# Three gathers a block in the first layer of a graph network, with sums in four row groups

**Trace summary.** How to read it: one execution, slowest core, us unless ns; L and a number is a source line. 1 busy time by engine, 2 the same in 40 slices (tenths; PEclk the granted TensorE clock), 3 DMA queues, 4 the chain that set the end, 5 groups by cost and what they waited for, 6 DMA issues and landing times.

```text
span 1202.2 us, 30432 instructions
## 1 busy us (share of the span) xinstructions
PE 849.3 (71%) x9310; PEld 783.0 (65%) x9408; DVE 1036.2 (86%) x2798; ACT 1067.9 (89%) x2780; POOL 869.7 (72%) x1133
## 2 busy tenths in 40 slices
PE   1589999999999999999899972444444444444444
PEld 1478999999989898888889861433333434334333
DVE  7899999989989989899988735888888888888886
ACT  2589999999999999999999945888888988889896
POOL 4777777777777777777777418777777777777771
PEclk9799999999999999999999995555555555555555
DMA  6346666666666666676666434888888889888894
GB/s 207 119 118 194 210 213 192 214 196 203 196 198 193 214 189 210 183 202 199 196 211 189 147 132 165 257 268 277 259 277 267 262 275 266 274 274 261 264 277 184
DMA packets 82230, 259.38 MB, mean 216 GB/s; under 512 B 19986, under 2 KB 20356, under 8 KB 82116
## 3 DMA queue, kind: packets, MB, share of 16 engines
q1 hardware_dynamic: 58948, 210.86, 55.4%
q0 software_dynamic: 22400, 46.91, 14.1%
q10 hardware_dynamic: 768, 0.20, 0.1%
HBM read 152.93 MB, written 104.37 MB: 214 GB/s over the span
## 4 chain that ended last, share of the span: by engine, by line
POOL 37%; issue 23%; ACT 19%; PE 7%; DVE 7%; DMA 4%; POOLq 2%; ACTq 0%; DVEq 0%
POOL X L694 30%; ACT work L804 11%; DMA X<-in_x,IDX 3%; ACT area L814 3%; ACT area L819 3%; PE p_O L984 2%; PE p_O L996 2%; POOL work L647 2%; POOL work L631 2%; POOL work L651 2%; PE p_T L959 1%; DVE ST L1419 1%; DVE area L1481 1%; ACT sd L776 1%; POOL factor L667 1%
## 5 line engine op out<-in xcount | busy, mean ns | idle before, releaser
L804 ACT ACTIVATE work<-X,shift,scale 128x128 f32<-128x128 f32 x1329 | 550.2, 518 | 2.0 <-DVE shift L1456 1.8
L694 POOL DMA_INDIRECT X<-in_x,IDX x392 | 389.2, 993 | 130.4 <-issue 97.3
L1419 DVE BATCH_NORM_STATS2 ST<-X 128x6 f32<-128x256 f32 x1176 | 409.4, 415 | 39.0 <-DMA X<-in_x,IDX 36.9
L1047 PE MATMUL p_O<-work 32*128 32x128 f32 x1984 | 205.4, 435 | 222.3 <-POOL work L635 138.8
L694 POOL DMA_INDIRECT X<-x_table,IDX x294 | 286.5, 975 | 93.2 <-issue 91.1
L1047 PEld LDWEIGHTS p_O<-work 32*128 32x128 f32 x1984 | 178.0, 323 | 242.8 <-issue 188.1
L804 ACT ACTIVATE p_O<-X,shift,scale 128x128 f32<-128x128 f32 x496 | 201.2, 444 | 25.4 <-DVE area L1503 23.1
L984 PE MATMUL p_O<-wnT,area 128*128 128x128 f32 x1568 | 217.6, 282 | 4.6 <-DVE area L1481 4.4
L996 PEld LDWEIGHTS p_O<-wsT,area 128*128 128x128 f32 x1568 | 206.8, 192 | 7.4
L996 PE MATMUL p_O<-wsT,area 128*128 128x128 f32 x1568 | 207.5, 275 | 5.2
L984 PEld LDWEIGHTS p_O<-wnT,area 128*128 128x128 f32 x1568 | 191.5, 192 | 7.3 <-DVE area L1481 7.2
(11 more groups left out here) (175 smaller groups left out, 1114.7 us busy)
## 6 DMA issues: line engine op xcount, KB each, us to landing
x_table<-area SPq DMA_DIRECT2D x98, 528.0 KB
X<-x_table SPq DMA_DIRECT2D x98, 528.0 KB
X<-in_x SPq DMA_DIRECT2D x98, 512.0 KB, 4.3
out_x<-area SPq DMA_DIRECT2D x98, 512.0 KB, 5.8
X<-in_x,IDX POOLq DMA_INDIRECT x392
X<-x_table,IDX POOLq DMA_INDIRECT x294
moved<-held SPq DMA_DIRECT2D x32, 12.2 KB
es<-in_src SPq DMA_DIRECT2D x1, 488.5 KB, 3.6
```

Source lines behind the costliest of these rows:

```text
L694: nc.gpsimd.indirect_dma_start(got(s)[:, k, 0:w], None, table, bass.IndirectOffsetOnAxis(ap=IDX[:, s, k:k + 1], axis=0)).then_inc(gathered ...
L804: last = nc.scalar.activation(o, row(l, s, r), ACT.Relu, bias=shift[:, s, r:r + 1], scale=scale[:, s, r:r + 1])
L1047: ends[half] = nc.tensor.matmul(outs1[p][g][:, c], SEL[1][q, p, part_of, :], H[1][q, p, draw, :], start=False, stop=(half == 1 and part_of ...
L1419: last = V.bn_stats(ST[:, s, r:r + 2, :].rearrange("p r k -> p (r k)"), pair.rearrange("p r c -> p c r"))
```

**Old kernel.**

| | before |
|---|---|
| time, median of 3 (lowest, highest) | 1205.93 us (1204.67, 1206.37) |
| the profiled execution: its own time, its span | 1204.19 us, 1202.2 us |
| ScalarE (ACT) busy | 1067.9 us, 89% |
| VectorE (DVE) busy | 1036.2 us, 86% |
| GpSimd (POOL) busy | 869.7 us, 72% |
| TensorE (PE) busy | 849.3 us, 71% |
| granted TensorE clock, 100 to 700 us | 1.00 of 2.4 GHz |
| granted TensorE clock, 730 us to the end | 0.50 |
| bytes moved | 259.38 MB in 82,230 packets |

**Computes.**

```
h = relu(layernorm(x))
x = x + h @ Ws.T + bs + segment_sum(h[dst] @ Wn.T + bn, src) / count(src)   # first layer
h = relu(layernorm(x))
deg = segment_sum(1, dst);  dis = deg ** -0.5
x = x + relu(segment_sum(h[src] * dis[src] * dis[dst], dst))                # second layer
```

**Change tried.** The first layer gathers three times a block, as the second did, and both layers use one set of tables. A gather serves 32 slots of each of four tiles; the first two hold the first 32 links of the eight tiles, and the third is shared by tile q and tile q + 4, whose links are filled in from its two ends (in the code DL row 2 and 3 select for either tile). VectorE spreads each group's codes by a mask over 4 x 128 columns into one of two buffers, and four matmuls with a mask matrix put them in place. The link factors of the second layer are spread and placed in the same way during the first, one group of blocks a step at steps 82 to 88. The eight transposed tiles lie two to a bank in four banks, and the sums run in four row groups, one bank each; the counts lie behind them in the fourth bank and are read after the eviction. The products use four banks in turn where there were five. An odd eleventh row's statistics are taken by an instruction that reads the row twice.

```diff
-PAIRS = BT // 2
-ROWS = BT + PAIRS
+QUADS = 4
+PARTS = 4
 DRAWS = 3
-ROWS1 = BT + DRAWS
+ROWS = BT + DRAWS
-BANKS = 5
...
-        p_T = [ps(f"p_T{g}", [P, GT * P]) for g in range(2)]
-        p_O = [ps(f"p_O{k}", [P, GT * P]) for k in range(BANKS)]
-        p_c = ps("p_c", [P, 512])
+        p_T = ps("p_T", [P, QUADS, 512])
+        p_O = [ps(f"p_O{k}", [P, GT * P]) for k in range(4)]
...
-            return p_O[(2 * off + g) % BANKS]
+            return p_O[2 * (off % 2) + g]
...
-                for k in range((PAIRS, DRAWS)[l]):
+                for k in range(DRAWS):
                     nc.gpsimd.indirect_dma_start(
                         got(s)[:, k, 0:w], None, table,
...
+                for k in range(DRAWS):
+                    for q in range(QUADS):
+                        of = slice(HALF * q, HALF * q + HALF)
+                        c = slice(P * k, P * k + P) if k < DRAWS - 1 else slice(0, 2 * P)
+                        part_of = SEL[0][of, p, k, :] if k < DRAWS - 1 else SEL[0][of, p, k:PARTS, :].rearrange("p a n -> p (a n)")
+                        nc.tensor.matmul(p_T[:, q, c], H[0][of, p, BT + k, :], part_of, start=False,
+                                         stop=(k == DRAWS - 1), skip_group_check=True)
...
-                for j in range(GT):
-                    for g in range(2):
-                        q = slice(SLOTS * g, SLOTS * g + SLOTS)
-                        nc.tensor.matmul(p_T[g][:, P * j:P * j + P], H[0][q, p, BT + j, :], SEL[0][q, p, j, :],
-                                         start=False, stop=(j == GT - 1), skip_group_check=True)
...
-                back, used = divmod(g + 1, 2)
-                if not first(i, 3 - back):
-                    pe.wait_ge(prod_used[used], i - 2 + back)
+                if not first(i, 2):
+                    pe.wait_ge(prod_used[g], i - 1)
...
+            def turn_lot(m):
+                pe.wait_ge(s_codes, m + 1)
+                if m > 0:
+                    pe.wait_ge(s_coded, m)
+                for k in range(PARTS):
+                    to = k if m < TB else min(k, DRAWS - 1)
+                    last = nc.tensor.matmul(scratch[:, to, :], codes4[:, m % 2, k, :], of_block[:, :], start=(to == k),
+                                            stop=(m < TB or k != DRAWS - 1), skip_group_check=True)
...
+            def spread(m, values):
+                if m > 1:
+                    dve.wait_ge(s_codeT, m - 1)
+                for k in range(PARTS):
+                    of = (slice(0, HALF), slice(0, HALF), slice(HALF, SLOTS), slice(SLOTS - 1, HALF - 1, -1))[k]
...
+                    if r + 1 < ROWS:
+                        two = own(l, s)[:, r:r + 2, 0:D] if r < BT else got(s)[:, r - BT:r - BT + 2, 0:D]
+                        of = two.rearrange("p r c -> p c r")
+                    else:
+                        of = got(s)[:, r - BT, 0:D].rearrange("p (c a) -> p c a", a=1).to_broadcast([P, D, 2])
...
-                dve.wait_ge(aT_ps, i + 1)
+                dve.wait_ge(aT_sb, 2 * i + 2)
...
-                V.reciprocal(rc[:, off % HT, :], p_c[:, 0:BT]).then_inc(counts_read, 1)
+                V.reciprocal(rc[:, off % HT, :], summed(off, 1)[:, 1, 2 * P:2 * P + BT]).then_inc(counts_read, 1)
...
-                for to, of, j in moves():
-                    act.dma_start(moved[to, 2, slot_of(of), :], DISL[of, j, :]).then_inc(s_moved, 16)
```

More of the change, by code:

```diff
@@ L96, in gnn @@
     GROUP_BLOCKS = TP // BT
-    COLS = GROUP_BLOCKS * PAIRS
     CHECKS = 8
@@ L103, in gnn @@
     BEGIN = {2: 3, 3: 17, 4: 31, 5: 45, 6: 59}
[L104 to L107, removed]
+    assert all(BEGIN[g] + 14 <= (GROUP_BLOCKS * g // LOT[0] - 1) * LOT[0] + LOT[0] - 1 - GATHER_AHEAD for g in BEGIN)
+    RUNS_AT, DIS_AT = 74, 81
+    COUNT_AT, SUM_AT = 89, 91
+    COUNTS, SCRATCH, TOTALS = 2 * P, 2 * P + BT, 2 * P + BT + PARTS * GROUP_BLOCKS
     NO_LINK = float(1 << 26)
@@ L120, in landed @@
     def landed(l, s, turn, off):
-        before = 16 * PAIRS * len(range(s, NB, RING[0])) if l else 0
-        return before + 16 * (PAIRS, DRAWS)[l] * place(l, turn, off)[2]
+        before = len(range(s, NB, RING[0])) if l else 0
+        return 16 * DRAWS * (before + place(l, turn, off)[2])
     def there(l, turn, off):
@@ L174, in group_of, with lot_at, tiles, of_half @@
         return min(i, NB - 1) // GROUP_BLOCKS
[L176 to L186, removed]
+    def lot_at(k):
+        if k == 2:
+            return 1
+        if DIS_AT < k <= DIS_AT + TB:
+            return TB + k - DIS_AT - 1
+        return next((g for g in BEGIN if BEGIN[g] + 11 == k), None)
+    def tiles(g):
+        return [(a, k, 2 * g + a + QUADS * k) for a in range(2) for k in range(2)]
+    def of_half(v, g):
+        return v.rearrange("p (k c) d -> p c k d", k=2)[:, 2 * g:2 * g + 2, :, :]
     def either(eng, fast, general):
@@ L213, in gnn @@
         ones = sb("ones", [P, P])
-        halves = sb("halves", [P, 2], bf16)
-        iota_n = sb("iota_n", [P, P])
+        quarters = sb("quarters", [P, QUADS], bf16)
         eps = sb("eps", [P, 1])
@@ L251, in gnn @@
         roots = sb("roots", [TP, TB, SLOTS])
-        dis2 = sb("dis2", [TP, TB, 2, SLOTS])
         ones_row = sb("ones_row", [TP, TB * SLOTS])
         work = sb("work", [P, TB * EC])
[L255 to L262, removed]
+        SRC = sb("SRC", [P, DRAWS, NB + max(LOT)], i32)
+        DL = sb("DL", [P, PARTS, NB])
+        DISL = sb("DISL", [P, DRAWS, NB])
+        both = sb("both", [P, 2, NB])
         SLOT = ROWS * XW
@@ L281, in gnn @@
         H = [work[:, 0:HW[l]].rearrange("p (a b c) -> p a b c", a=HR[l], b=KEPT[l]) for l in range(2)]
[L282 to L286, removed]
+        SW = [HR[l] * PARTS * P for l in range(2)]
+        SEL = [work[:, HW[l]:HW[l] + SW[l]].rearrange("p (a b c) -> p a b c", a=HR[l], b=PARTS) for l in range(2)]
+        SEL_high = work[:, HW[0]:HW[0] + SW[0]].bitcast(bf16).rearrange("p (a b c h) -> p a b c h", a=HR[0], b=PARTS, h=2)
+        sizes = (HR[0] * BT * XW, HT * 2 * GT * P, 2 * 2 * (GT * P + 2 * BT))
         area = sb("area", [P, max(sum(sizes), 9 * (EC + P) // 2)])
@@ L337, in gnn, with summed @@
         g_c = gen(4)
-        p_T = [ps(f"p_T{g}", [P, GT * P]) for g in range(2)]
-        p_O = [ps(f"p_O{k}", [P, GT * P]) for k in range(BANKS)]
-        p_c = ps("p_c", [P, 512])
+        p_T = ps("p_T", [P, QUADS, 512])
+        p_O = [ps(f"p_O{k}", [P, GT * P]) for k in range(4)]
         p_s, p_n = p_O[0:2], p_O[2:4]
+        counts = p_T[:, QUADS - 1, COUNTS:COUNTS + BT]
+        scratch = p_T[:, QUADS - 1, SCRATCH:TOTALS].rearrange("p (k n) -> p k n", k=PARTS)
+        totals = p_T[0:1, QUADS - 1, TOTALS:TOTALS + 2 * CHECKS]
         def out0(off, g):
-            return p_O[(2 * off + g) % BANKS]
-        banks_dis = (p_O[1], p_c)
-        outs1 = ((p_O[0], p_O[2]), (p_O[3], p_O[4]), p_T, banks_dis)
+            return p_O[2 * (off % 2) + g]
+        outs1 = ((p_O[0], p_O[1]), (p_O[2], p_O[3]), (p_T[:, 0, :], p_T[:, 1, :]), (p_T[:, 2, :], p_T[:, 3, :]))
+        def summed(off, g):
+            return aT[:, off % 2, g, 0:GT * P + 2 * BT * g].rearrange("p (a c) -> p a c", a=2)
         def found(b):
-            bank, at = (p_T[0], b) if b in LOOKUPS[0] else (p_O[(b - 2) // 4], (b - 2) % 4)
+            bank, at = (p_T[:, 0, :], b) if b in LOOKUPS[0] else (p_O[(b - 2) // 4], (b - 2) % 4)
             return bank[0:TP, (PER + 1) * at:(PER + 1) * (at + 1)]
[L357 to L369, removed]
         def product(m):
-            return p_O[3 + m // 4][:, P * (m % 4):P * (m % 4) + P]
+            return p_O[2 + m // 4][:, P * (m % 4):P * (m % 4) + P]
         s_samples = sem("samples_loaded")
@@ L502, in _ @@
                 load(0, 0, s)
[L503 to L516, removed]
+            schedule(0, sp, lambda turn, off: step(0, turn, off))
             for s in range(HR[0]):
@@ L750, in digit, with take_lot @@
                                      ).then_inc(s_digits, 1)
[L752 to L762, removed]
+            def take_lot(m):
+                act.wait_ge(s_codeT, m + 1)
+                if m < TB:
+                    if m > 0:
+                        act.wait_ge(s_tab, m)
+                    nc.scalar.activation(codeT[:, :, :], scratch, ACT.Copy, bias=TOP, scale=-1.0).then_inc(s_coded, 1)
+                else:
+                    c = slice(GROUP_BLOCKS * (m - TB), GROUP_BLOCKS * (m - TB) + GROUP_BLOCKS)
+                    nc.scalar.copy(DISL[:, :, c], scratch[:, 0:DRAWS, :]).then_inc(s_coded, 1)
             act.wait_ge(s_wT, 2)
@@ L794, in normalise @@
                             act.wait_ge(y_ready, i - HR[1] + 1)
-                if l == 1 and first(i, HR[1]) and i == HR[1] - 1:
-                    act.wait_ge(s_disT, 2)
+                if l == 1 and first(i, HR[1]) and i == 2:
+                    act.wait_ge(s_open, 1)
                 for r in rows:
@@ L813, in spill_h @@
                     act.wait_ge(prod_ready[g], i - HT + 1)
```

(143 more changed lines are left out.)

181 lines of the change are left out of this document (69 added, 112 removed).

**Forecast.** ScalarE, nearly full beside TensorE and VectorE, was to drop back and TensorE to bound the first layer; -24 (blocks) + 5 (lots) - 1 (tail) = -20, shaded to -21, gave 1185 us, range 1170 to 1202.

**Outcome.** The kernel now needs 1.1% less time.

The changed kernel takes 1191.49 us (median of 4 runs, 1191.22 to 1192.92) where the kernel before took 1205.3 us (4 runs, 1201.87 to 1206.37). The ratio is 0.9893, 95% interval [0.9877, 0.991]: 13.8 us faster by the medians, 11 to 15 us by the interval. The profiled execution's span went from 1202.2 to 1189.8 us.

What follows compares the result with a forecast made beforehand.

Steps and rivals of the forecast that it cites:

- ScalarE as the limit before: First layer, 300 to 500 us: ScalarE busiest at 195.5 of 200 us; one row less takes 0.41 of 6.5 us a block.
- TensorE as the next limit: First layer after the change: TensorE bounds the block, at 188.8/30 = 6.29 us before any discount.
- The discount to 6.2: TensorE's first-layer sums: four row groups overlap, so 1.0 us a block instead of 1.12, and TensorE needs about 6.2.
- The saving a block: First layer: block falls from a mean of 6.6 to about 6.35 us; 0.25 us over some 95 blocks saves 24 us.
- The lots: Four small products for each of fourteen lots replace seven transposes; about 5 us added on TensorE in all.
- Start "about even": Startup, before the first layer's blocks: about even, so nothing gained or lost in the sum.
- The second layer: Limited by GpSimd's gathers, which the change leaves alone; tables ready sooner bring almost nothing there.
- Four banks instead of five as the way to lose: Products in both halves: TensorE waits for VectorE's addition, 0.4 us a block, 38 us back, near 1222 us; no separate chance.
- the tail: End of the first layer: the turned factors leave it, about 1 us off.
- a small allowance: Whole kernel: the summed saving of -20 us was shaded to -21.

**Why the prediction was right on the time and wrong on the cause.**

The main cause: before the change GpSimd paced the first layer from about block 40 of 98 on, and the fourth gather that went was a fifth of its turn. Its four gathers, 1.25 us apart, and its own normalised row made turns of 6.4 to 6.9 us, and blocks 40 to 70 took 6.77 us each; after the change they took 6.40, 11 of the 13.8 us gained. With the fourth gather put back alone, the changed kernel took 1211.1 us, all of the gain lost; with only that gather taken from the kernel before, it took 1189.8 us instead of 1206.0. After the change TensorE paces most of the layer, with ScalarE close behind, and so the time stopped at 1191.5 us.

- **ScalarE as the limit before: wrong from block 40 on.** The prediction read the busy shares (ScalarE 195.5 of 200 us), let the removed row take ScalarE out of the way and the block fall to TensorE's pace, and set nothing for GpSimd in this layer. With one ScalarE row a block taken away and four gathers kept, the kernel before took 1206.6 us, no gain. GpSimd was busy only 153.5 of the 200 us from 300 on, but each gather is followed by 0.30 us that counts as "issue", and of the 46.5 us in which it was not busy only 1.8 are put down to another engine; the chain of waits from 300 to 340 us runs through GpSimd alone. The Trainium skill, Perfetto Trace Analysis, "Identifying the Most-Contended Engine", tells to find the limiting engine by the occupancy of Vector, Scalar and GpSimd; this stretch does not agree: the pacing engine had the lowest occupancy of the three, 77% against 98 and 90. From 100 to 300 us it does agree: ScalarE, 199.9 us busy of 200, is the one on the chain for most of it.
- **ScalarE did pace the blocks ahead of that.** Blocks 7 to 40 took 6.52 us each, and 6.52 with the fourth gather left out: ScalarE held them, while GpSimd, started six blocks ahead, used up its lead. The row alone gave nothing there either (6.51), since GpSimd's pace was reached sooner; with both out they took 6.32.
- **The row does count, but second.** With the gather and the row both taken from the kernel before it took 1173.1 us, against 1189.8 with the gather alone. With the gather gone ScalarE goes round in 6.45 us; so the removed row is needed for the last 0.2 us of the block (6.507 to 6.304 in blocks 7 to 70), down to TensorE's 6.28.
- **TensorE as the next limit: right.** It was priced at 6.29 us, and from one block's sums to the next it measures 6.28 in the kernel with gather and row taken out, and 6.28 to 6.47 in the changed one. The discount to 6.2, by sums at 1.0 us in four row groups, was wrong: 24 instructions in four groups of 32 partitions take 1.09 us, as 16 in two groups of 64 did. A weight load of 32 partitions took 186 ns, one of 64 took 187 and one of 128 took 192, so that the smaller loads were not shorter ones; whether the loads set the 1.09 us was not tried. The Trainium skill, TensorE: Matmul & The Clock Gate, "LDWEIGHTS (loading the stationary operand)", says that a load's time goes by its columns and not by its rows; the trace agrees for these three, though the loads of the identity matrix, of the same shape as the last, took 141 ns. With the bias products taken from the changed kernel it took 1178.1 us, so TensorE did pace it. ScalarE, forecast to drop to 6.1 us and out of the way, stayed on a quarter of the chain from 300 to 500 us.
- **The saving a block: right in size, in part by luck.** 0.25 us was forecast, 0.234 came in blocks 7 to 70. The block before (6.6) and TensorE's floor were right; that the gather, priced at nothing, went together with the row was luck for the number, since the row alone brings none of it. The 0.234 is the mean of 0.11 in blocks 7 to 40 and 0.37 in blocks 40 to 70, and the forecast multiplied it by 95 blocks where it holds for 63.
- **The lots: too cheap by their place.** A lot is the four small products that put the link codes or factors of one group of blocks in place. 5 us net were forecast for all fourteen. Each now takes 0.99 us of TensorE, the engine that paces, and the seven lots of link factors have no forerunner in these blocks (the seven transposes they replace ran at the layer's tail, in 0.68 us). Blocks 70 to 91 gained 0.8 us instead of 5. With one product instead of four in each of these seven lots, their blocks took 6.51 instead of 7.18 us. A product with 14 columns is no bargain: its instructions have a mean of 264 ns, those with 128 columns 281.
- **Start "about even": wrong.** It lost 3 us by the first block and 4.1 by block 7. The first lot lies on the path to the first gather: spreading takes 0.9 us on VectorE, where shifting the codes took 0.4; eight product instructions take 1.90 us, where one transpose took 0.46; and copying and decoding the codes takes 2.55 us instead of 2.10. The first indirect gather starts at 30.73 instead of 27.95 us. The granted clock over the first 60 us was 0.65, before 0.86, but that is not the change's doing: three variants of the changed kernel had 0.86 or 0.87 and two of the kernel before 0.66, and the first block (the start of one ScalarE instruction that runs once a block) came at 75.0 to 75.3 us in the three and at 73.2 to 73.3 in the two. Kernels of like clock are 2.4 to 2.7 us apart there.
- **The second layer: right.** It took 491 us from block 97 to the end in both kernels; tables ready sooner brought nothing.
- **Four banks instead of five as the way to lose: rightly held small.** TensorE waited 0.9 us in 200 for VectorE's additions before its products, or 0.03 us a block against the 0.4 that this rival needed. No run gave the fifth bank back.
- **The sum.** Forecast were -24 for the layer's blocks, +5 for the lots, -1 for the tail and nothing for the start, about 1185 us with a small allowance. By the starts of that same instruction the spans gave +4.1 up to block 7, -14.7 to block 70, -0.8 to block 91, -1.6 to block 97 and +0.6 behind it: -12.4 us in the two profiled executions. So the start was forecast 4 us too low and the blocks with their lots, -19 against -15.5, 3.5 us too well; the tail was right.

**What to carry to other kernels.**

Where several engines stand within a few per cent of each other, the busy shares don't say which one paces: follow the chain of waits through the stretch, and count the gaps behind an engine's gathers as its work. Price each removal by who comes next: here the ladder was GpSimd 6.77 (blocks 40 to 70), ScalarE 6.45 to 6.52, TensorE 6.28 and VectorE 6.20 us a block, and a removal is worth no more than the step down to the next rung. An engine that works ahead, as GpSimd did by six blocks, can be the slowest and stay hidden until its lead is used up; so read the chain in more than one stretch, and compare blocks early and late. Small helpers (a lot of four tiny products) must be priced at what they hold of the engine that will pace after the change, not of the one that paces now.

**What the runs showed of the hardware.**

Products of 32 partitions in four row groups were no faster than of 64 in two, for the same number of columns in a group: 1.09 us a block in both kernels at the full clock. Indirect gathers of 128 rows that GpSimd issues one behind the other stood 1.25 us apart, of which the profile counts 0.94 as busy. The first lot's eight product instructions took 1.90 us where the record shows a granted clock of 0.50, and 1.89 in three variants where it shows 1.00; later lots took 0.99 at 1.00. So the recorded clock does not explain the slow first lot, and what does is open. The changed kernel with its fourth gather back was 5 us slower than the kernel before; 4.5 us of that were there at block 7 (126.6 against 122.1 us), the changed kernel's later start.
